# Gates of the first two experts spread by TensorE, normalisations moved to ScalarE, tree steps reordered, and three products of zeros at the start

**Profile.** The page is one execution under the profiler, slowest core; times in us unless marked ns, Lnnn a source line. Parts: engine busy times, 40 slices in busy tenths (PEclk is TensorE's granted clock), DMA queues, the critical chain, the costliest instruction groups (busy, mean ns, idle before and its releaser), DMA issues.

```text
span 653.0 us, 9774 instructions
## 1 busy us (share of the span) xinstructions
PE 584.8 (90%) x3062; PEld 423.1 (65%) x3062; DVE 477.7 (73%) x1023; ACT 431.8 (66%) x707; POOL 337.1 (52%) x288
## 2 busy tenths in 40 slices
PE   4799999699997899879889799999999889879996
PEld 3587777454554455557768576777688776657774
DVE  5789887678886858398798786686746768847763
ACT  3466645467874857367466488878876659867774
POOL 2345556410001000067556778878864446958876
PEclk9799999658997969899899799999999999989999
DMA  8421331665463700603234000000000000000000
GB/s 254 169 66 65 130 118 45 184 158 102 131 121 97 139 8 3 234 0 130 71 125 129 2 0 2 2 1 1 1 2 1 0 2 2 1 0 18 17 16 18
DMA packets 21588, 41.83 MB, mean 64 GB/s; under 512 B 2897, under 2 KB 7633, under 8 KB 20273
## 3 DMA queue, kind: packets, MB, share of 16 engines
q1 hardware_dynamic: 21536, 41.21, 22.2%
HBM read 33.73 MB, written 7.47 MB: 63 GB/s over the span
## 4 chain that ended last, share of the span: by engine, by line
PE 52%; issue 20%; POOL 10%; ACT 8%; DVE 8%; DMA 1%; POOLq 0%; ACTq 0%; DVEq 0%
PE bank L1346 8%; PE bank L1348 7%; PE bank L1347 7%; POOL QS L492 5%; PE bank L1341 4%; PE bank L1456 4%; PE bank L1453 4%; PE bank L1454 4%; PE bank L1574 3%; PE bank L1594 3%; ACT xn L600 2%; PE bank L1723 2%; DVE xn L924 2%; PE bank L1438 1%; ACT KS L593 1%
## 5 line engine op out<-in xcount | busy, mean ns | idle before, releaser
L492 POOL TENSOR_TENSOR QS<-work,KS 128x512 fp32r<-128x512 f32 x72 | 94.5, 1313 | 127.0 <-ACT KS L593 127.0
L593 ACT ACTIVATE KS<-work 128x512 fp32r<-128x512 f32 x160 | 96.3, 629 | 48.4 <-DVE work L1131 47.5
L583 POOL TENSOR_TENSOR QS<-work,KS 128x512 fp32r<-128x512 f32 x88 | 111.9, 1297 | 29.6 <-ACT KS L593 29.2
L812 ACT ACTIVATE work<-bank,tb_s 128x512 f32<-128x512 f32 x128 | 81.5, 686 | 41.5 <-PE bank L1348 39.2
L1273 DVE SCALAR_TENSOR_TENSOR work<-bank,limit_s,work 128x512 f32<-128x512 f32 x128 | 89.7, 742 | 3.2 <-PE bank L1723 1.9
L756 ACT ACTIVATE work<-bank 128x1024 f32<-128x1024 f32 x64 | 77.8, 1247 | 19.6 <-PE bank L1594 12.9
L1226 DVE TENSOR_SCALAR dec<-bank,tb_s 128x512 bf16<-128x512 f32 x64 | 48.0, 749 | 51.5 <-PE bank L1348 51.2
L1346 PE MATMUL bank<-xhi,up_hi 128*128 128x512 f32 x144 | 63.0, 438 | 5.5 <-DVE work L1127 3.5
L1161 DVE SCALAR_TENSOR_TENSOR work<-work,caps_s 128x256 f32<-128x256 f32 x64 | 45.2, 707 | 26.3 <-ACT work L756 25.9
L1346 PE MATMUL bank<-xhi,tin_s 128*128 128x512 f32 x128 | 62.9, 491 | 0.0
L452 POOL TENSOR_TENSOR rstd<-veps,mhalf 128x4 f32<-128x4 f32 x24 | 27.6, 1152 | 64.2 <-DVE veps L918 64.2
(11 more groups left out here) (155 smaller groups left out, 1346.0 us busy)
## 6 DMA issues: line engine op xcount, KB each, us to landing
tin_s<-g_rows SPq DMA_DIRECT2D x32, 512.0 KB, 5.6
QS<-q_rows SPq DMA_DIRECT2D x14, 192.0 KB
KS<-k_rows SPq DMA_DIRECT2D x14, 192.0 KB
q_rows<-mix_w SPq DMA_DIRECT2D x8, 256.0 KB, 2.9
k_rows<-mix_w SPq DMA_DIRECT2D x8, 256.0 KB, 2.3
QS<-q_rows SPq DMA_DIRECT2D x18, 96.0 KB
KS<-k_rows SPq DMA_DIRECT2D x18, 96.0 KB
X<-in_x SPq DMA_DIRECT2D x4, 256.0 KB, 6.1
```

Source lines behind the costliest of these rows:

```text
L492: nc.gpsimd.tensor_tensor(node_lo[j % LAG], h_s[:, j % 4, :], node_hi[j % LAG].bitcast(F32), ALU.subtract).then_inc(s["h_lo"], 1)
L583: nc.gpsimd.tensor_tensor(node_lo[j % NODES], h_s[:, j % 4, :], node_hi[j % NODES].bitcast(F32), ALU.subtract).then_inc(s["h_lo"], 1)
L593: return nc.scalar.activation(dst, src, ACT.Copy, **kw)
L812: nc.scalar.activation(act_s[:, j % 4, :], bank[:, j % 4, :], ACT.Silu, bias=tb[:, i:i + 1]).then_inc(s["silu"], 1)
```

**Old kernel.**

| what | value |
|---|---|
| time, median of 3 runs (lowest, highest) | 653.43 us (653.19, 653.55) |
| profiled execution: its own time, its span | 654.81 us, 653.0 us |
| TensorE matmul busy | 584.8 us, 90% |
| TensorE weight load busy | 423.1 us, 65% |
| VectorE busy | 477.7 us, 73% |
| ScalarE busy | 431.8 us, 66% |
| GpSimd busy | 337.1 us, 52% |
| mean granted TensorE clock | 0.939 of full |

**Reference program.**

```python
ln = lambda x: (x - mean) / sqrt(var + 1e-5)
x = x + 0.5 * moe(ln(x))      # moe0
x = x + attention(ln(x))      # attn: latent, 16 heads, causal, clipped scores
x = x + 0.5 * moe(ln(x))      # moe1, the same weights
x = x + 0.5 * trees(ln(x))    # tree0: 8 trees of depth 7
x = x + mix(ln(x))            # 9 gated shifts of a value, layer norm, gamma, beta
x = x + 0.5 * trees(ln(x))    # tree1

def moe(x):                   # 8 experts, the best 2 of each token, and a shared one
    scores = softmax(x @ router_w)
    sel = top_2(scores + expert_bias)
    y = swiglu(x, sw1, sw2, sw3)
    for e in range(8):
        y += where(e in sel, scores[e], 0) * swiglu(x, w1[e], w2[e], w3[e])
    return y

def trees(x):
    logits = x @ W_in.T + b_in            # 8 trees x 255 nodes
    # from the root, logits > 0 goes right; 8 nodes of each tree are on the path
    return (silu(logits) * on_path) @ W_out.T
```

**Modification.**

- moe0, batch 0: the gates of experts 1 and 2 no longer come through DRAM. VectorE repeats a column of `ghl` 128 times, TensorE transposes it (`spread`), ScalarE copies it to SBUF. The read of the first pair of gates (`k == 0`) is left out for that batch. The split of the up weights is done in three pieces instead of two, and other steps of that batch (normalisations, splits of x and of the down weights) are put elsewhere in it.
- From the third normalisation on, all are done by ScalarE with scale and bias (`normalised` in ScalarE's program, 4 activations) after a product on GpSimd (`shift_of`), and none by VectorE.
- At attention's end TensorE no longer waits for the last output's bank; that wait stands ahead of expert 2 of moe1. Several steps of moe1's first batch come one expert later (`late`), and so do the splits of later weights.
- Trees: the output products of a tree are issued ahead of the transposes of that step; in the last phase, batch 1, the add of the residual, statistics and normalisation come about a step later and the copy of y one step earlier.
- Three float32 products of zeros, 128 x 512, into a bank that nobody reads, ahead of TensorE's wait for the constants.

```diff
         UP_A, UP_B = slice(0, 4 * P), slice(4 * P, NX * 2 * P)
+        UP_B1, UP_C = slice(4 * P, 8 * P), slice(8 * P, NX * 2 * P)
         ident = sb("ident_s", [P, P])
...
+        repeats = lgT, ck_x
+        first_gates = avT[:], att[:].rearrange("p t h e -> p (t h e)")
         tout_hi, tout_lo = (t[:, 0:4, :].rearrange("p a (c d) -> p (a c) d", c=4) for t in (QS, KS))
...
-        SCALED = [7, 8, 9, *range(15, 24)]
+        SCALED = [*range(2, 24)]
...
     for k in range(NE // 2):
+        if m == b == k == 0:
+            continue
         if b:
...
             for i in range(NX):
-                if (b or p == A + 1) and i == (1 if last else 2):
+                late = int(first and p == A + 1)
+                if (b or late) and i == (1 if last else 2 + late):
                     rstd_of(n0 + b - 2)
+                    shift_of(n0 + b - 2)
                 if last and i == 8:
                     rstd_of(n0 + b - 1)
-                if first and p == 0 and i == 1:
+                    shift_of(n0 + b - 1)
+                if first and p == 0 and i == 5:
                     rstd_of(2)
+                    shift_of(2)
                 if p == 0:
...
                     tail_copy(p, b)
-                if first and i == 0 and p == 0:
-                    weights_high("down", 0)
-                    weights_T(s, 0)
-                if first and p == 0 and i in (2, 5):
-                    x_high(1 + i // 5, 1 + i // 5)
-                if (b or p == A + 1) and i == (5 if last else 6):
+                if first and p == 0:
+                    if i == 0:
+                        weights_high("down", 0)
+                        weights_T(s, 0)
+                    if i < 2:
+                        act.wait_ge(s["spread_ps"], i + 1)
+                        copy(first_gates[i], bank[:, (psT, psO)[i], :]).then_inc(s["spread"], 1)
+                    if i == 2:
+                        x_high(1, 1)
+                    if i == 6:
+                        normalised(2, 2)
+                    if i == 8:
+                        x_high(2, 2)
+                if (b or late) and i == (2 if last else 3 + late):
+                    normalised(n0 + b - 2, before_of(b - 1))
+                if (b or late) and i == (5 if last else 6 + late):
                     x_high(n0 + b - 2, before_of(b - 1), psR if last and ahead else psT)
...
                 nb, nt = (b, t + 1) if t < TREES - 1 else (b + 1, 0)
-                if not first and t == (3 if final and b == 1 else 2):
+                if not first and t == 2:
                     tail_copy(p, b)
...
                     mixture_scaled(NB - 1)
-                if final and b == 1 and t == 2:
+                if final and b == 1 and t == 3:
                     normalised(n0 - 1, NB - 1)
-                if final and b == 1 and t == 4:
+                if final and b == 1 and t == 5:
                     x_high(n0 - 1, NB - 1)
...
             chain = n0 + b - 2
+            late = int(first and p == A + 1)
             for i in range(NX):
...
                     if i == 1:
-                        dve.wait_ge(s_x[2], 16)
                         normalised(1, 1)
-                        normalise(2, 2)
+                    if i == 2:
+                        up_low(1, UP_C)
+                    if i == 3:
+                        x_low(1, 1)
                         dve.wait_ge(w_hi["down"], 1)
...
                         V.tensor_tensor(lo, src, hi.bitcast(F32), ALU.subtract).then_inc(w_ready["down"], 1)
-                    if i == 2:
-                        x_low(1, 1)
-                    if i == 3:
-                        normalised(2, 2)
                     if i == 4:
                         router_1(s, 1, psR)
+                        dve.wait_ge(s_x[2], 16)
+                        normalise(2, 2)
                     if i == 5:
...
                         router_2(s, 1, 3)
-                    if i == 7:
+                    if i == 8:
                         x_low(2, 2)
                 elif not last:
-                    if i == 0:
+                    if i == late:
                         router_1(s, b + 1, psR)
-                    if 2 <= i <= 5:
-                        router_2(s, b + 1, i - 2)
-                if b or p == A + 1:
-                    if i == 0:
+                    if 2 <= i - late <= 5:
+                        router_2(s, b + 1, i - late - 2)
+                if b or late:
+                    if i == late:
                         if chain < NB:
...
                         statistics(chain, before_of(b - 1))
-                    if i == 1:
+                    if i == 1 + late:
                         aggregate(chain)
-                    if i == (3 if last else 4):
-                        normalised(chain, before_of(b - 1))
-                    if i == (5 if last else 7):
+                    if i == (5 if last else 7 + late):
                         x_low(chain, before_of(b - 1), psR if last and ahead else psT)
...
-                    dve.wait_ge(s_G[(i - 1) // 2], 16 * (NB * (p // 2) + b + 1))
-                    V.tensor_tensor(a, u_ps, gates[i - 1], ALU.mult).then_inc(s["sg"], 1)
+                    if first and p == 0 and i < 3:
+                        dve.wait_ge(s["spread"], i)
+                    else:
+                        dve.wait_ge(s_G[(i - 1) // 2], 16 * (NB * (p // 2) + b + (1 if i > 2 else 0)))
+                    gate = (first_gates if first and p == 0 and i < 3 else gates)[i - 1]
+                    V.tensor_tensor(a, u_ps, gate, ALU.mult).then_inc(s["sg"], 1)
                     dve.wait_ge(s["sg"], NE * b + i)
...
                 router_2(s, 0, part)
-            up_low(1, UP_B)
+            dve.wait_ge(s["ghl"], 1)
+            for e in range(2):
+                V.tensor_copy(repeats[e][:].rearrange("p (c d) -> p c d", c=TT), ghl[:, :, e:e + 1].to_broadcast([P, TT, P])).then_inc(s["repeated"], 1)
+            up_low(1, UP_B1)
         over_batches(p, body)
-        normalised(n0 + NB - 2, NB - 2)
         x_low(n0 + NB - 2, NB - 2, psR if ahead else psT)
...
                         mixture_aggregate(NB - 1)
-                    if t == 6:
-                        mixture_gamma(NB - 1)
-                    if t == 7:
-                        tail_add(p, b, False)
                 else:
-                    if t == (7 if final and b == 1 else 3):
+                    if final and b == 1 and t == 0:
+                        tail_add(p, 0, False)
+                    if not (final and b == 1) and t == 3:
                         tail_add(p, b, False)
...
                         aggregate(n)
-                    if final and b == 1 and t == 0:
+                    if final and b == 1 and t == 1:
+                        wait_apart(dve, x_new, n0 - NB)
                         statistics(n0 - 1, NB - 1)
-                    if final and b == 1 and t == 1:
+                    if final and b == 1 and t == 2:
                         aggregate(n0 - 1)
...
                     x_low(n0 - 2, NB - 2)
-                if final and b == 1 and t == 5:
+                if late and t == 7:
+                    mixture_gamma(NB - 1)
+                if final and b == 1 and t == 6:
                     x_low(n0 - 1, NB - 1)
+                if final and b == 1 and t == 7:
+                    tail_add(p, b, False)
                 if not final and t == 7:
...
+pe.wait_ge(setup_p, 2)
+for _ in range(3):
+    mm(bank[:, 0, :], ghl[:, 0, :], ghl[:].rearrange("p a b -> p (a b)"), start=True, stop=True)
 pe.wait_ge(s_const, 16)
...
     i.then_inc(sM["ghl_ps"], 1)
+def spread(sM, e, bk):
+    pe.wait_ge(sM["repeated"], e)
+    for c in range(TT):
+        ins = xpose(bank[:, bk, c * P:(c + 1) * P], repeats[e - 1][:, c * P:(c + 1) * P])
+    ins.then_inc(sM["spread_ps"], 1)
...
             for i in range(NX):
-                if first and p == 0 and i == 2:
-                    pe.wait_ge(w_ready["up"], 2)
+                if first and p == 0 and i in (2, 4):
+                    pe.wait_ge(w_ready["up"], 1 + i // 2)
                 if i == 0 and not last and not (first and p == 0):
                     router_mm(s, b + 1, NB * p + b + 2)
+                if first and p == A + 1 and i == 2:
+                    pe.wait_ge(*free[psH])
                 if not (first and p == A + 1 and i < 2):
...
                     pe.wait_ge(w_ready["down"], 1)
+                    pe.wait_ge(s["spread"], 2)
                 down_mm(NX * b + i - LAG)
...
                         weights_T(s, 0)
-                    if i in (2, 5):
-                        xn_T(1 + i // 5)
+                        spread(s, 1, psT)
+                        spread(s, 2, psO)
+                    if i == 2:
+                        pe.wait_ge(s["spread"], 1)
+                        xn_T(1)
+                    if i == 7:
+                        xn_T(2)
                     if i == 3:
...
         output(NB - 1)
-        pe.wait_ge(*free[psH])
```

(24 more changed lines are left out.)

**Estimate beforehand.** The prediction took TensorE, busy for 90% of the span, to bound most of the kernel. Start 5, seams 4 and tree1 4 us summed to 13 us saved, giving 640.5 us, with a range of 633 to 649 us.

**Outcome.** Faster: a run takes 4.2% less time than it did.

The kernel after takes 626.78 us (median of four runs, 624.24 to 633.63) against 653.49 us (653.19 to 653.80): the ratio is 0.9578, with a 95% interval of 0.9549 to 0.9607, a gain of 26.7 us. The run of 633.63 us fell into a slower state of the chip, at a lower granted clock, and is left out of the ratio. The forecast was 640.5 us and its range ended at 633 us. The profiled execution has a span of 625.3 us against 653.0 us.

A forecast was written before the change was run, and what follows sets the result against it.

The forecast's parts named there:

- The seams: Between phases, TensorE waits for VectorE's normalisation; moving it to ScalarE saves about 1.4 us each, 4 us in all.
- the later wait at attention's end: At attention's end, TensorE's wait comes later; counted together with the moved normalisations as 4 us in all.
- The start: In moe0's first batch, about 3 us from expert 1's gate stop and 4 us from slow products, less 2: 5 net.
- The stop of the first batch for the gates: At the start, expert 1 waits 5.4 us for gates through DRAM; spreading them on the chip gains about 3 us.
- VectorE becomes the limit, less 2 us: In batch 0, VectorE, already busy over 4 of every 5 us, becomes the limit and takes back 2 us.
- The trees: In tree1, copying y before the normalisation removes TensorE's 4.5 us wait; 4 us counted, part given back to later waits.
- The rival in the prediction: ScalarE stops for GpSimd at each normalisation, late SiLUs hold TensorE up in every batch: 656 us; chance of slower 0.04.

**Why the prediction was wrong.**

The direction was right. The size was not: 13 us were forecast and 26.7 us measured. Two parts make up most of the gain and are about equal. One is the move of the layer norm's normalisation in the MoE phases from VectorE to ScalarE, where it also stands one expert earlier: with those put back on VectorE and the rest kept, the kernel took 643.1 us (ratio to before 0.978, against 0.958 with the move), and moe1, the second MoE phase, went from 94.3 back to 104.3 us, of 106.7 us before the change. The other is the reordering of the tree steps: by itself it took the two tree phases from 103.2 and 113.5 us to 99.4 and 106.5 us, 10.8 us in all, with a ratio of 0.982. The span fell by 27.7 us: 10.0 by the move in moe1, 2.4 by the later steps there, 10.8 in the trees, 5.3 in attention, 0.4 in the mix, less 1.2 at the start. Without attention's share, which no run assigns to a part of the change, 22.4 us remain, still more than the 20.5 us at the end of the forecast's range.

**The seams (4 us forecast; 12.4 us measured in moe1 alone).** The prediction took a VectorE normalisation of 3.02 us against 1.64 us on ScalarE, 1.4 us at each seam between phases, and with the later wait at attention's end counted 4 us of some 10 us of waits. That term was mis-sized. At the seam behind moe1 the reckoning held: the stop fell from 3.51 to 2.42 us, 1.1 us. But TensorE stood for VectorE's normalisation three more times inside moe1's batches (3.08, 1.85 and 0.88 us), and all three went. At each of them the input of the normalisation had been ready for 2.0 us while VectorE worked off its queue, so 4.9, 5.0 and 4.0 us passed from the input to the last normalised tile; on ScalarE it was 2.0 us in each batch. The prediction priced the difference of two durations and left out the queue ahead of them. How much of this a place one expert earlier on VectorE would have given was not tried.

In all, TensorE stood 7.7 us less in moe1 (7.1 against 14.8 us) and was busy 4.7 us less (87.2 against 91.9 us) with the same products. The second part is its clock: before, it spent 17.1 us of moe1 at the lower of its two levels (1.2 GHz), after 3.4 us. The forecast had no term for the clock behind those stops, although it priced just that at the start.

Why VectorE was slow there: four instructions of 0.33 us each became up to 1.33 us apiece when GpSimd's 1.3 us subtractions ran beside them, while ScalarE's took 0.48 to 0.50 us. Nine of VectorE's twenty in moe1 lasted over 1 us before the change, and each of the nine ended 0.08 or 0.09 us after a GpSimd instruction ended. The Trainium skill, page "SBUF — State Buffer", section "Who interferes with whom", says that a VectorE `tensor_scalar` can run in a mode that takes the port pair shared with GpSimd, that the later one of the two then fully blocks, and that ScalarE never waits for anyone's port. The durations and these ends agree with it; that the lock is the mechanism was not tried by itself.

With the later steps of moe1's first batch and the wait at attention's end put back, moe1 took 98.6 us. So these steps, of which the prediction counted only the wait, are worth 4.3 us beside the move and 2.4 us without it.

**The start (5 us forecast; 1.2 us lost until attention).** The stop of the first batch for the gates did vanish, as predicted. But the split of the down weights on VectorE went behind a new 2.16 us split of the up weights and ended at 25.75 us, and TensorE stood 4.01 us for that instead of 3.16 us for the gates; half rate followed in both. The failed step is "VectorE becomes the limit, less 2 us". VectorE's load was read a little high too: it was busy 15.8 of the 20 us from 15 to 35 us, just under 4 of every 5. The order of its queue decided, not the sum: with those two splits exchanged, and no work taken off, the stop was 0.60 us and moe0, the first MoE phase, 4.7 us shorter in the trace (the time, 625.5 us, can't be told from 626.8 us). The products of zeros ended before the transposes, as forecast, and are worth nothing that was measured: alone in the kernel before they gave a ratio of 0.9994 (0.9966 to 1.0022), and without them the changed kernel's ratio was 0.9621 (0.9559 to 0.9682), which overlaps its own.

**The trees (4 us forecast; 10.8 us measured).** The edit in tree1, the last phase, was read rightly and priced low: tree1 lost its 4.50 us stop for the copy of y, another of 1.93 us, and a half-rate stretch of 3.4 us, 7.0 us in all. The prediction had discounted it for later waits that did not come. It left out tree0 altogether: issuing the output products ahead of the transposes covers four waits of 0.91 to 0.93 us for a normalisation, and tree0 fell from 103.2 to 99.4 us.

**Attention (no term; 5.3 us measured).** Its program hardly changed. Over the eight traces of this study its length goes with its granted clock: 138.6 us at 0.89 of full, 140.2 at 0.88, 141.7 and 141.4 at 0.86, 143.9 and 143.2 at 0.85, 144.7 at 0.84, 145.7 at 0.83, with VectorE and ScalarE busy for the same 104 and 100 us in each. The clock differs between executions of one kernel too: seven runs of the kernel before on one chip took 651.9 us at a mean granted clock of 0.952 up to 660.1 us at 0.932. What sets where the clock falls in attention stays open; each kernel was profiled once, so these 5.3 us can't be put down to a part of the change.

**The rival in the prediction**, that ScalarE would stop for GpSimd's power and product and hold TensorE up in every batch, did not come. ScalarE waited for GpSimd's product 9.6 us in nine waits over the run, but TensorE stood for ScalarE's normalisations only 3.1 us in two.

**What to carry to other kernels.**

When the chain of waits shows one engine's short instruction before many stops of TensorE, price the move of it by the whole way from its input to its end, the queue ahead of it included, and not by the difference of two durations. Add half of the half-rate stretch that may follow a stop; it doesn't always come (a stop of 3.08 us in moe1 was followed by none before the change, and by 3.4 us with the MoE normalisations put back on VectorE). When an edit removes a wait near the start, list what stands next in each engine's queue at that point: a later split or copy may simply take its place. A TensorE product whose inputs are ready (here the output products) belongs ahead of one that waits for a long chain.

**What the runs showed of the hardware.**

- The same VectorE `tensor_scalar` of 128 x 128 float32, SBUF to SBUF, took 331 to 1,330 ns in one phase, with GpSimd at work beside it; ScalarE's version stayed between 478 and 496 ns. The 4-times spread hides behind a median of 336 ns. In the kernel before, all thirteen that lasted over 1 us ended 0.08 or 0.09 us after a GpSimd instruction.
- 5.49 us of float32 products of zeros, then 0.68 us idle, 0.63 us of transposes and 1.61 us idle, gave full rate for only about half a microsecond of router products; the half rate returned before the first expert, where it also stood without them. The Trainium skill, page "TensorE: Matmul & The Clock Gate", Part 1, says that a monitor sets the clock by how busy the array has been lately. That agrees with the fall here; no run tried the zeros with dense work right behind them.
- A kernel's attention phase varied from 138.6 to 145.7 us with the same work, in step with a granted clock of 0.89 to 0.83.
- The granted clock fell to half early in moe1, for 6.8 us, in all four kernels that wait for an output bank at attention's end and take the first steps of moe1 one expert earlier, and in none of the four others.
